# Input tiles in places of their own, and two weight loads moved to another queue, in a transformer kernel on eight cores

### What does this kernel compute?

```python
x = L0_attn_a_query                                   # (2, 1024, 512), float32
x = x + _L0_attn_a_ref(_layernorm(x), Wq, Wk, Wv, Wout, lambdas, rms_weight)
x = x + _L0_ffn_ref(_layernorm(x), router_w, down_w, up_w)
x = x + _L0_attn_b_ref(_layernorm(x), ln_w, ln_b, W_in, b_in, W_out, b_out)
x = x + _L0_ffn_ref(_layernorm(x), router_w, down_w, up_w)

# in _L0_attn_a_ref, H = 16 heads in two halves of D = 16:
q = (query @ Wq).reshape(bsz, tgt_len, 2 * H, D)
k = (query @ Wk).reshape(bsz, tgt_len, 2 * H, D)
v = (query @ Wv).reshape(bsz, tgt_len, H, 2, D)
q = apply_rotary_interleaved(q, cos, sin)
k = apply_rotary_interleaved(k, cos, sin)
```

### What does the change do?

All eight input tiles get a place of their own: `x` now spans the spaces of `q1` and `q0`, the normalised tiles those of `k1` and `k0`. No load of a tile waits any more, and no normalisation waits for a transpose. The order of the loads on SyncE's queue is another: the rotary tables (`trig`) come after all tiles, and the value weights (`restv`) between tile 5 and tile 6. The first 128 columns of Wq and Wk are issued from ScalarE's queue, ahead of ScalarE's other work. Waits for all tiles normalised and all transposed now stand ahead of the first uses of `q0` and `k0`. The semaphores that count the stores of pieces also count tiles 4 to 7, so what is waited for on them is 16 higher. The engines' orders of work stay as they are.

```diff
--- before.py
+++ after.py
@@ -235,7 +235,7 @@
     max14 max15 max16 max17 max18 max19"""
 POOL_ORDER = """rstd0 rstd1 rstd2 rstd3 rstd4 rstd5 rstd6 rstd7 turn1 less1 least1 turn5 less5 turn7 const0 less7 least5
     least7 const1"""
-LOADS = "x0 x1 ident x2 wq wk x3 x4 trig x5 x6 x7 restv restq restk constants"
+LOADS = "x0 ident x1 x2 x3 x4 x5 restv x6 x7 trig restq restk constants"
 ROWS_AT = {6: 3, 7: 3, 9: 3, 10: 3, 11: 1, 12: 3, 13: 1, 14: 3}
 
 
@@ -272,8 +272,8 @@
         def sem(name):
             return ctx.enter_context(nc.semaphore("n_" + name))
         v, rot = (late.ys[:, 2 * i:2 * i + 2].rearrange("p g (b e) -> p (g b) e", e=E) for i in range(2))
-        x, xn = early.q1[:].bitcast(F32), early.k1[:].bitcast(F32)
-        assert (R, E) == (GH, T // 2)
+        xs, xns = ([place[:].bitcast(F32) for place in pair] for pair in ((early.q1, early.q0), (early.k1, early.k0)))
+        assert (R, E, NT) == (GH, T // 2, 2 * R)
         st, mv, rstd = sb("st", [P, R, 6]), sb("mv", [P, R, 2]), sb("rstd", [P, R, 1])
         mhalf = sb("mhalf", [P, 1])
         wh, wl = ([sb(f"w{n}{i}", [P, KC, E], F32R) for i in "vqk"] for n in "hl")
@@ -304,6 +304,17 @@
         def half(h):
             return slice(h * HALF, (h + 1) * HALF)
 
+        def x_of(t):
+
+            return xs[t // R][:, t % R], (s_x if t < R else s_first)[t % R]
+
+        def xn_of(t):
+            return xns[t // R][:, t % R]
+
+        def stored(p):
+
+            return 16 + 16 * NSTORE * (p // RB + 1)
+
         def projection(p):
 
             g, h, w = p // 4, p // 2 % 2, p % 2
@@ -353,16 +364,15 @@
             ops.tensor_tensor(pieces[:, p % RB, 2], rot[:, p % RB], pieces[:, p % RB, 1], ALU.subtract)\
                 .then_inc(s_turn[engine_of(p)], 1)
 
+        def load_w(eng, n, cols, done):
+            eng.dma_start(stage[n][:, :, cols], a[("Wv", "Wq", "Wk")[n]].rearrange("(c p) n -> p c n", p=P)[:, :, cols])\
+                .then_inc(s_win[done], 16)
+
         @block.sync
         def _(sp):
             def load_x(t):
-                if t >= R:
-                    sp.wait_ge(s_xn, t - R + 1)
-                sp.dma_start(x[:, t % R], x_tiles[t]).then_inc(s_x[t % R], 16)
-
-            def load_w(n, cols, done):
-                sp.dma_start(stage[n][:, :, cols], a[("Wv", "Wq", "Wk")[n]].rearrange("(c p) n -> p c n", p=P)[:, :, cols])\
-                    .then_inc(s_win[done], 16)
+                place, landed = x_of(t)
+                sp.dma_start(place, x_tiles[t]).then_inc(landed, 16)
 
             def store(p):
                 g, w, h, _ = projection(p)
@@ -380,20 +390,21 @@
                 elif word == "constants":
                     early.load_constants(sp, a)
                 else:
-                    n, cols, done = {"wq": (1, first_w, 0), "wk": (2, first_w, 1), "restv": (0, slice(0, E), 2),
+                    n, cols, done = {"restv": (0, slice(0, E), 2),
                                      "restq": (1, rest_w, 3), "restk": (2, rest_w, 4)}[word]
-                    load_w(n, cols, done)
+                    load_w(sp, n, cols, done)
+            sp.wait_ge(s_xn, NT)
             for p in range(4):
                 store(p)
-            for i in range(RB):
-                sp.wait_ge(s_first[i], 16 * NSTORE)
+            for p in range(RB):
+                sp.wait_ge(s_first[p], stored(p))
+            sp.wait_ge(s_tp, NT)
             early.stack(sp, piece_scr, early.q0, early.k0, 0)
-            sp.wait_ge(s_tp, NT)
             early.stack(sp, piece_scr, early.q1, early.k1, 1)
             for p in range(4, NTURN):
                 store(p)
-            for i in range(RB):
-                sp.wait_ge(s_first[i], 16 * NSTORE * (NTURN // RB))
+            for p in range(NTURN - RB, NTURN):
+                sp.wait_ge(s_first[p % RB], stored(p))
 
         @block.vector
         def _(dve):
@@ -407,16 +418,15 @@
                 vec.stream_shuffle(place, projection(p)[3], [i ^ 2 for i in range(32)]).then_inc(s_swap, 1)
 
             def stat(t):
-                dve.wait_ge(s_x[t % R], t // R * 16 + 16)
-                vec.bn_stats(st[:, t % R], x[:, t % R]).then_inc(s_stat, 1)
+                tile, landed = x_of(t)
+                dve.wait_ge(landed, 16)
+                vec.bn_stats(st[:, t % R], tile).then_inc(s_stat, 1)
                 dve.wait_ge(s_stat, 2 * t + 1)
                 vec.bn_aggr(mv[:, t % R], st[:, t % R]).then_inc(s_stat, 1)
 
             def norm(t):
                 dve.wait_ge(s_rstd, 2 * t + 3)
-                if t >= R:
-                    dve.wait_ge(s_tp, t - R + 1)
-                vec.tensor_scalar(xn[:, t % R], x[:, t % R], mv[:, t % R, 0:1], rstd[:, t % R],
+                vec.tensor_scalar(xn_of(t), x_of(t)[0], mv[:, t % R, 0:1], rstd[:, t % R],
                                   ALU.subtract, ALU.mult).then_inc(s_xn, 1)
 
             def low_x(t):
@@ -485,6 +495,7 @@
                 elif name == "least":
                     least(pool, nc.gpsimd, n)
                 elif n == 0:
+                    pool.wait_ge(s_tp, NT)
                     early.constant_rows(pool, nc.gpsimd, early.q0, early.k0, 0)
                 else:
                     pool.wait_ge(s_tp, NT)
@@ -512,7 +523,7 @@
                 if t >= RT:
                     pe.wait_ge(s_xtl, t - RT + 1)
                 for c in range(KC):
-                    mm = nc.tensor.transpose(tp[t % RT][:, c * P:(c + 1) * P], xn[:, t % R, c * P:(c + 1) * P], ident[:])
+                    mm = nc.tensor.transpose(tp[t % RT][:, c * P:(c + 1) * P], xn_of(t)[:, c * P:(c + 1) * P], ident[:])
                 mm.then_inc(s_tp, 1)
 
             def value(t):
@@ -552,6 +563,9 @@
 
         @block.scalar
         def _(act):
+            for n in (1, 2):
+                load_w(act, n, first_w, n - 1)
+
             def evacuate(p):
                 act.wait_ge(s_pj, p + 1)
                 if p >= 2 * RB:
@@ -561,7 +575,7 @@
             def cast(p, part):
                 wait_turn(act, ("add", "less")[part], p)
                 if part == 0 and p >= RB:
-                    act.wait_ge(s_first[p % RB], 16 * NSTORE * (p // RB))
+                    act.wait_ge(s_first[p % RB], stored(p - RB))
                 nc.scalar.copy(pieces[:, p % RB, part], rot[:, p % RB]).then_inc(s_cast, 1)
 
             def high_weight(m):
```

### Where does the old version spend its time?

One profiled execution on the slowest core, in us unless ns is written; L12 is line 12 of the kernel. 1 busy time (PEld: TensorE's weight loads), 2 busy tenths in 40 slices (PEclk: granted clock), 3 DMA queues, 4 the chain that ended last, 5 costly groups with the idle time before them and its releaser, 6 DMA issues. The chain is left out here.

```text
span 587.0 us, 9267 instructions; the slowest of 8 cores (584.2 to 587.0 us)
## 1 busy us (share of the span) xinstructions
PE 519.4 (88%) x3497; PEld 292.0 (50%) x3504; DVE 428.0 (73%) x617; ACT 300.1 (51%) x455; POOL 363.1 (62%) x250
## 2 busy tenths in 40 slices
PE   2699899779989999699999999999798899989775
PEld 1587576323324444134354244443355687757553
DVE  4776485697878678769678676768198889997535
ACT  2353231566767767457667468589452323422211
POOL 2240378889898999996588651897331145667540
PEclk9999999899989999989999799999898999999779
DMA  8917903800602705104408500000121610100001
GB/s 185 293 62 232 265 1 126 163 18 15 168 0 74 162 1 108 73 1 127 109 1 220 176 2 1 1 1 1 51 97 50 222 34 18 37 2 1 0 1 36
DMA packets 30012, 45.98 MB, mean 78 GB/s; under 512 B 5392, under 2 KB 17296, under 8 KB 29968
## 3 DMA queue, kind: packets, MB, share of 16 engines
q1 hardware_dynamic: 28672, 43.16, 26.9%
q10 hardware_dynamic: 1296, 2.23, 1.1%
HBM read 33.32 MB, written 12.06 MB: 77 GB/s over the span
## 5 line engine op out<-in xcount | busy, mean ns | idle before, releaser
L687 DVE TENSOR_REDUCE nm<-score 128x2 f32<-128x1024 f32 (+3 forms) x140 | 150.5, 1111 | 50.8 <-PE score L674 28.6
L1284 ACT ACTIVATE plain<-score 128x1024 f32<-128x1024 f32 (+1 forms) x112 | 96.9, 897 | 45.9 <-PE score L1077 26.9
L1336 POOL TENSOR_TENSOR base<-base,plain 128x2048 f32<-128x2048 f32 x22 | 99.8, 4537 | 22.7 <-PE acc L1097 12.9
L1077 PE MATMUL score<-q,k 98*128 98x512 bf16 (+7 forms) x384 | 90.5, 337 | 5.3 <-DVE nm L687 2.4
L1137 DVE TENSOR_TENSOR base<-base,plain 128x1536 f32<-128x1536 f32 (+1 forms) x30 | 55.3, 1842 | 12.1 <-ACT plain L1284 7.7
L669 PE MATMUL score<-k,q 48*128 48x512 bf16 (+3 forms) x336 | 51.3, 343 | 10.8 <-ACT plain L1284 4.5
L1284 ACT ACTIVATE base<-score 128x1024 f32<-128x1024 f32 x48 | 48.8, 1024 | 19.7 <-PE score L1083 12.3
L1097 PE MATMUL acc<-plain,vg 128*32 128x512 f32 (+3 forms) x576 | 51.0, 469 | 0.0
L1077 PEld LDWEIGHTS score<-q,k 112*128 112x128 bf16 (+1 forms) x384 | 29.8, 100 | 40.2 <-issue 19.1
L669 PEld LDWEIGHTS score<-k,q 48*128 48x128 bf16 x336 | 13.6, 94 | 55.6 <-issue 20.6
L1438 POOL TENSOR_TENSOR m_rstd<-m_rstd,m_half 128x1 f32<-128x1 f32 x10 | 8.3, 826 | 48.6 <-DVE m_rstd L1434 48.6
(11 more groups left out here) (305 smaller groups left out, 1194.6 us busy)
## 6 DMA issues: line engine op xcount, KB each, us to landing
q<-piece_scratch SPq DMA_DIRECT2D x32, 192.0 KB, 4.4
k<-piece_scratch SPq DMA_DIRECT2D x32, 192.0 KB, 5.6
piece_scratch<-n_pieces SPq DMA_DIRECT2D x12, 256.0 KB, 3.5
piece_scratch<-raws SPq DMA_DIRECT2D x6, 512.0 KB, 5.3
raws<-in_W_in SPq DMA_DIRECT2D x4, 768.0 KB, 10.3
q<-in_query SPq DMA_DIRECT2D x8, 256.0 KB, 5.0
v_scratch<-ys ACTq DMA_DIRECT2D x8, 256.0 KB, 4.1
vg<-v_scratch SPq DMA_DIRECT2D x4, 512.0 KB, 6.5
```

Source lines behind the costliest of these rows:

```text
L687: return vec.tensor_reduce(out, src, AX.X, ALU.max, negate=True)
L1077: mm = nc.tensor.matmul(banks[x][:, y], kst[n % SLOTS][c, place_, j * P:(j + 1) * P], qst[n % SLOTS][c, place_, h * HALF + t0:(h + 1) * HA ...
L1284: nc.scalar.activation(tile_of(n, v)[:, heads[0]:heads[-1] + 1, t0:HALF].rearrange("p (b a) t -> p b a t", a=each), score[k % RING][:, :, ...
L1336: nc.gpsimd.tensor_tensor(total, total, tile_of(n, v)[:, :, t0:HALF], ALU.add)\
```

### How fast was the old version?

| | value |
|---|---|
| time, median of 3 runs | 590.0 us (589.7 to 590.33) |
| time of the profiled execution | 588.77 us |
| its span on the slowest core, core 0 | 587.0 us |
| spans of the 8 cores | 584.2 to 587.0 us |
| mean granted TensorE clock, the two dies | 0.965 and 0.968 |
| busy on core 0: TensorE matmul | 519.4 us, 88% |
| VectorE | 428.0 us, 73% |
| GpSimd | 363.1 us, 62% |
| ScalarE | 300.1 us, 51% |

### What was predicted before the run?

The prediction took input tile arrival as the bound, with tile 6 behind the value weights remaining after the change. The first projection would come 3.5 us earlier, nearly all kept: 590.0 less 3.3 is 586.7 us, range 585.3 to 588.9.

### What happened to the run time?

The kernel needs nearly the same time, 0.4% less.

The changed kernel took 588.29 us (median of 20 runs) against 590.32 us for the kernel before (20 runs, taken in turn with it). The ratio is 0.996, 95% interval 0.9942 to 0.9978: 2.4 us less, between 1.3 and 3.4. The ratio and its interval leave out the slow runs (one of each kernel, 639.18 and 613.86 us) and the medians don't, so 2.4 us, and not the difference of the medians, is what the change was worth.

A forecast was written before the change was run, and what follows sets the result against it.

The forecast's parts named there:

- The cause of the gain: Load phase: removing the waits before the loads of tiles 4 to 7 brings tile 5 early; VectorE had idled 3.08 us.
- When tile 6 lands: Load queue: 3.47 MB at 250 GB/s takes 13.9 us; tile 6's statistics begin near 16.0, the first projection near 18.4.
- The size of the shift: TensorE's first projection: starts near 18.4 us instead of 21.89, 3.5 us earlier.
- The rotary tables: Load queue: land last of what the turns need, near 20 to 21 us, before the first turn; nothing given back.
- The passage to the end: Behind the first stage: work is driven by dependencies, so nearly all of the shift, 3.3 us, reaches the end.
- The other side: Load phase: two queues and short rows slow DMA to about 175 GB/s, tile 6 near 21.5, 592.0 us; slower 0.06.

### Why the prediction held in direction and range and was wrong in its bound

The prediction said 586.7 us, 3.3 us less than before, with 585.3 to 588.9 us as its range. Measured were 588.29 us and a ratio of 0.996 (0.9942 to 0.9978), so 2.4 us less. Direction and range held. They held in part by luck: the first projection gained half of what was forecast, and a second gain that the prediction didn't have made up for some of it. The steps:

**The cause of the gain: right.** It was that tiles 4 to 7 no longer wait for a free place, so tile 5 comes in time. Before, VectorE stood idle 3.08 us for tile 5 on core 0 and TensorE's first projection waited behind. With nothing but the places and the removed waits, all loads in the old order on one queue, the first projection started at 19.54 us instead of 21.19 (means of 8 cores). The second queue alone, on the kernel before, made the first projection 2.06 us later and the time 3.1 us longer (ratio 1.0053, 1.0023 to 1.0083). So the main cause of the faster time is the removed waits, and the second queue is a cost. The new order of the loads, which the prediction gave no gain, is the second cause. At the first row unit of the scores (means of 8 cores) the removed waits alone gave 2.07 us; the new order on top of them, still on one queue, 1.09 more; and the second queue took 0.51 back, which leaves the 2.65 of the change. By the time alone the removed waits are not told from no gain (589.71 us, ratio 0.997, 0.9934 to 1.0005); this split rests on the traces, one execution of each kernel.

**When tile 6 lands: met on core 0, but it was not the bound.** 3.47 MB at 250 GB/s gave 16.0 us, and on core 0 it landed near 16.07. The 250 was 210 GB/s divided by a busy share of 0.84, and that working doesn't hold: with the same share the changed kernel moved 253, and on core 0 of the kernel before the engines moved 102 GB/s from 4 to 6 us at a share of 1.00 and 310 from 14 to 16 us at 0.99. The start near 1.5 us stood in no row either; on core 0 of the changed kernel nothing moved before 2 us. So the 16.0 is luck in part. With the two weight blocks back on SyncE's queue, where tile 6 was waited for, its statistics began at 16.57 us (mean).

The forecast took 16.0 us as the start of tile 6's statistics, and so the first projection at 18.4 us. VectorE only reached tile 6 at 17.04 us and the projection came at 19.40. The step that failed counted the two weight blocks by their bytes alone and not by their place. Tile 1's statistics began at 8.58 us instead of 4.62 (means). Issued from ScalarE's queue at 0.74 and 1.25 us the two blocks shared the DMA engines with tiles 0 and 1, which made 2.2 of these 4.0 us: with the blocks back on SyncE's queue tile 1's statistics began at 6.42 us. The other 1.8 us came with the new order, in which the identity stands ahead of tile 1. Behind tile 1 VectorE had no wait left on 7 of 8 cores until the transposed lower parts were done. Its list of work was then the bound, 10.8 us long from tile 1 to the first projection (19.41 less 8.58). The cores show it one by one: tile 1's statistics began between 7.67 and 10.00 us, and on the 7 cores the first projection followed 10.70 to 10.72 us later.

Two pairs of kernels show which bound holds. First projection, means of 8 cores, us:

| | value weights ahead of tiles 6 and 7 | behind tile 7 |
|---|---|---|
| weight blocks on the tiles' queue | 18.94 | 18.04 |
| weight blocks on ScalarE's queue | 19.41 | 19.43 |

With two queues the place of the value weights is worth nothing, with one it is worth 0.90 us. With the blocks on the tiles' queue and the value weights behind tile 7 the kernel took 586.68 us, a ratio of 0.9925 (0.9903 to 0.9948) to before. At the first projection the 1.78 us of the change add up from 1.65 by the removed waits and 0.60 by the new order of the loads, less 0.47 by the second queue. The 0.47 alone isn't clear of the spread between cores (2.3 us in the changed kernel). The second queue cost 1.39 us where tile 6 was out of the way (19.43 less 18.04), and 2.06 us on the kernel before.

The Trainium skill, DMA: Bandwidth & Descriptors, Queues, rings and completion order, says that each DMA engine takes turns between the queues that have work for it, a packet at a time. The lateness of tile 1 agrees with that: the second queue made it 2.2 us later in the changed kernel (8.58 against 6.42) and 2.3 us in the kernel before (6.88 against 4.62), and the 0.5 MB that it carries are 2.1 us at 253 GB/s. The two queues divided the engines instead of adding to them. The same page's Rules for kernel authors say that spreading transfers over issuing engines doesn't help bandwidth. In the first 20 us the engines moved 258 GB/s with the blocks on the second queue and 251 with them back on SyncE's (means of 8 cores), which is in line with it; no run here moved the same loads in the same order and changed only the queue.

**The size of the shift: read from one core.** The sum started at core 0, where the first projection began at 21.89 us, while the mean of 8 cores was 21.19. Of the 1.7 us by which the forecast shift of 3.5 exceeded the measured 1.78 at the first projection, 0.7 is this and 1.0 is the wrong bound (19.41 against 18.4).

**What was left out on the other side: the value weights.** The prediction said that TensorE ran without a gap worth the name from the first projection until it waited for the stacked pieces. The trace of before has one of 1.24 us on core 0, ahead of projection 4 (third row; the others are ScalarE, which makes the value weights' high part, and VectorE, which makes tile 4's low part):

```profile
23.12 1.15 ACT L570 ACTIVATE n_whv<-ys 128x512 fp32r<-128x512 f32 x2 [2.12 <-DMA ys<-in_Wv]
...
24.78 0.69 DVE L424 TENSOR_TENSOR n_xtl<-n_tp,n_xth 128x512 fp32r<-128x512 f32 x1 [0.72 <-ACT n_xth L574]
...
47.95 0.47 PE L538 MATMUL n_pj<-n_xth,n_whq 128*128 128x512 f32 x1 [1.24 <-issue]
```

Before, ScalarE waited 2.41 us (mean) for the value weights at about 20 to 23 us. The high part of tile 4, in its list behind them, waited too, and VectorE waited 1.02 us (mean) for that. In the changed kernel these weights land in time and both waits are 0 on all cores. Projection 4 then starts 25.32 us after the first, not 26.22, and TensorE's gap ahead of it is 0.02 us, not 0.81 (means). The stretch from the first projection to the first row unit follows VectorE's wait for tile 4 in all kernels: 44.1 us with 1.02 us of it, 43.7 with 0.58 (the waits removed alone), 43.6 with 0.53 (the second queue alone), and 42.9 to 43.2 in the four kernels without it. So the first row unit came 2.65 us earlier, 0.9 more than the first projection. No run changed the place of the value weights in the kernel before and nothing else, so that this is the whole of the 0.9 us is not shown.

**The rotary tables: right.** They were issued last of what the turns need, and on no core did a turn wait for them; on core 0 they landed near 18.4 and 20.4 us.

**The passage to the end: right.** 2.65 us at the first row unit and 2.4 us (1.3 to 3.4) in the time agree; nothing that can be measured was given back in the 520 us behind. The other kernels in which the first row unit came earlier say the same: 2.07 us there and 1.8 in the time for the removed waits alone, 3.16 and 2.7 with the blocks back on SyncE's queue, 4.08 and 4.4 with the value weights behind tile 7 as well, 2.93 and 3.0 for the changed kernel with the value weights behind tile 7. With the second queue alone the two are less close, 1.52 us later and 3.1 us longer (1.4 to 4.9).

**The other side: it didn't come.** It said that with two queues the DMA engines slow to about 175 GB/s, so that tile 6 comes near 21.5 us (the sum gives 21.9) and the time is 592.0 us. They moved 253 GB/s in the first 20 us of core 0, against 210 before. With the waits removed and one queue it was 257, so the rise came with the removed waits. The second queue did cost time, but by the order in which tiles arrive and not by the rate.

### What carries over to other kernels?

At a load phase ask of each consumer in its own order which transfer it needs next, and lay the transfers in that order in one queue; a second queue that starts at the same moment takes its bytes out of the first, and the tile needed first is the one that pays. When the last arrival stops being the bound, add up the consumer's own busy time from its first arrival: if that sum reaches past the last arrival, only an earlier start helps. And take the start of a sum from all cores: here one core was 0.7 us off the mean, on a gain of 2.

### What did the runs show that was not expected?

- Tile 1 was late by 4.0 us in the changed kernel (8.58 against 4.62 us, means of 8 cores), and the second queue is only 2.2 of it. The rest goes with the order of the loads: with the identity, 64 KB, ahead of tile 1 on one queue its statistics began at 6.42 and 6.03 us, with tile 1 ahead of the identity at 4.62 and 4.83, although 64 KB at 253 GB/s is 0.26 us. Up to tile 4 nothing else differs in these orders, but no run moved the identity alone.
- A busy share of the DMA engines near 1 says little of the rate: on core 0 of the kernel before they moved 102 GB/s at a share of 1.00 from 4 to 6 us, and 310 GB/s at 0.99 from 14 to 16 us.
- The order of independent loads, with no other work changed, moved the first projection by 0.90 us or not at all (18.94 to 18.04, and 19.41 to 19.43), according to which other load bounded it. A load order tried on its own can thus look worthless while another arrival hides it.
